# Projection bias by a TensorE product, slot gates in three places, and a last dispatch without warming products

### Which function is being tuned?

```python
x = x + cross_attention(layernorm(x), ctx, Wq, Wk, Wv, Wp, bp)
x = x + self_attention(layernorm(x), w_tor, b_tor, in_proj, out_w, out_b)
x = x + ffn(layernorm(x), expert_indices, expert_weights, w1, w2, bias)

# cross_attention ends in
out = softmax(scores + causal) @ v            # two heads of 64
return out @ Wp.T + bp
# ffn: token rows are sorted by expert
h = gelu(ragged_dot(xs, w1)); ys = ragged_dot(h, w2) * weight
return zeros.at[tok].add(ys) + bias
```

### What does the change do?

Three things change. The bias row is added to the first head's folded values by a product of the identity with `row_sb`, in the same PSUM accumulation as the values (probabilities divided by their sum add up to one); Pool's addition is gone, and VectorE's first residual step reads `x_sb`. The slot gates of each of the three groups are made at three places between turns and residuals in place of all at the end. The warming products between the last two gathers are gone, and the copy of the first gathered tile goes from VectorE to ScalarE.

```diff
-            g.tensor_tensor(xbp[:], x_sb[:], row_sb[:, 0, :].rearrange("p (o d) -> p o d", o=1).to_broadcast([128, S, D]),
-                            ALU.add).then_inc(s["xbp_done"], 1)
...
-                for t, lo, b in ((1, 0, GATHER_BANK[1]), (3, 4, GATHER_REST)):
+                for t, lo, b in ((0, 0, GATHER_BANK[0]), (1, 0, GATHER_BANK[1]), (3, 4, GATHER_REST)):
...
-                v.scalar_tensor_tensor(out=x1a[:, t], in0=bank[XO_BANK[t]][:, 0:D], scalar=rsum[:, t, 0:1], in1=xbp[:, t],
+                v.scalar_tensor_tensor(out=x1a[:, t], in0=bank[XO_BANK[t]][:, 0:D], scalar=rsum[:, t, 0:1], in1=x_sb[:, t],
...
-            dve.wait_ge(s["xbp_done"], 1)
...
-                for t in (0, 2, 3):
+                for t in (2, 3):
...
+                pe.wait_ge(s["rows_in"], 16)
+                pe.wait_ge(s["ident_done"], 1)
                 for t in (2 * i, 2 * i + 1):
-                    last = mm(bank[VP_BANK[i]][:, t % 2 * XH * D:(t % 2 + 1) * XH * D], ctx_sb[:, t], fold_sb[:].rearrange("p h d -> p (h d)"),
-                              start=True, stop=True)
+                    out_t = bank[VP_BANK[i]][:, t % 2 * XH * D:(t % 2 + 1) * XH * D]
+                    mm(out_t, ctx_sb[:, t], fold_sb[:].rearrange("p h d -> p (h d)"), start=True, stop=False, skip_group_check=True)
+                    last = mm(out_t[:, 0:D], ident[:], row_sb[:, 0, :], start=False, stop=True, skip_group_check=True)
...
             residual(0)
+            pe.wait_ge(s["gate_done"], 1)
+            slot_gates(0)
             residual(1)
             turn(2)
+            slot_gates(1)
             residual(2)
             residual(3)
-            pe.wait_ge(s["gate_done"], 1)
-            slot_gates(0, G * S)
+            slot_gates(2)
             keep_warm(LAST_WARM)
...
                 gather(t)
-                if t < S - 1:
+                if t < S - 2:
                     keep_warm(GATHER_WARM)
...
                     if e == 0:
-                        pe.wait_ge(s["xg_done"], 3)
-                        pe.wait_ge(s["xg_act"], 1)
+                        pe.wait_ge(s["xg_done"], 2)
+                        pe.wait_ge(s["xg_act"], 2)
```

More of the change, by code:

```diff
@@ L136, in perceiver_layer @@
         xnT = [None] + [sb(f"xnT{i}", [128, S, B]) for i in (1, 2)]
-        xbp = sb("xbp", [128, S, D])
         nscore = sb("nscore", [128, S, XH, B])
@@ L193, in perceiver_layer @@
         ident_zeroed ident_done  half_done ones_b_done tri_done iota_done eps_done
-        rstd_done idx_done mask_zeroed mask_done slot_done xbp_done tor_zeroed tor_done pick_done pickw_done
+        rstd_done idx_done mask_zeroed mask_done slot_done tor_zeroed tor_done pick_done pickw_done
         gate_done      qkv_done expr_done x2b_done fold_done vp_ps vp_done vp_late
@@ L284, in _ @@
             g.tensor_copy(idx_f[:], idx_sb).then_inc(s["idx_done"], 1)
-            pool.wait_ge(s["x_in"], 16)
-            pool.wait_ge(s["rows_in"], 16)
-            g.tensor_tensor(xbp[:], x_sb[:], row_sb[:, 0, :].rearrange("p (o d) -> p o d", o=1).to_broadcast([128, S, D]),
-                            ALU.add).then_inc(s["xbp_done"], 1)
             pool.wait_ge(s["pick_done"], TOPK)
@@ L825, in _, with slot_gates @@
                     bias_1(t + 1)
-            def slot_gates(n0, n1):
-                for n in range(n0, n1):
-                    k, t = n // S, n % S
+            def slot_gates(k):
+                for t in range(S):
+                    n = k * S + t
                     e0 = min(GROUPS[k][0], E - 3)
                     last = mm(bank[GATE_BANK][0:width(k), 3 * n:3 * n + 3], chunk(t, k), gate[:, t, e0:e0 + 3], start=True, stop=True)
-                if n1 == G * S:
+                if k == G - 1:
                     last.then_inc(s["gates_ps"], 1)
@@ L905, in hidden @@
                     if e == 0:
-                        pe.wait_ge(s["xg_done"], 3)
-                        pe.wait_ge(s["xg_act"], 1)
+                        pe.wait_ge(s["xg_done"], 2)
+                        pe.wait_ge(s["xg_act"], 2)
                     elif e == 4:
-                        pe.wait_ge(s["xg_act"], 2)
+                        pe.wait_ge(s["xg_act"], 3)
                     for c in range(FC):
```

### What does the profiler show before the change?

The page is one execution under the profiler, slowest core; times in us unless marked ns, Lnnn a source line. Parts: engine busy times, 40 slices in busy tenths (PEclk is TensorE's granted clock), DMA queues, the critical chain, the costliest instruction groups (busy, mean ns, idle before and its releaser), DMA issues.

```text
span 68.0 us, 1141 instructions
## 1 busy us (share of the span) xinstructions
PE 59.3 (87%) x368; PEld 47.5 (70%) x368; DVE 36.5 (54%) x133; ACT 24.1 (35%) x64; POOL 11.5 (17%) x43
## 2 busy tenths in 40 slices
PE   5999699979799959999798989999999999978600
PEld 1258356857446449999685569999999999877500
DVE  1006799689997998999978660011141011413610
ACT  0606067598135436400328216452250542300000
POOL 5871609103334000000025400000000000000000
PEclk9999999999999999999999999999999999999996
DMA  0799699999820000000000000000000000000023
GB/s 0 221 348 323 208 325 412 417 417 417 340 92 0 0 0 10 0 0 0 0 0 5 0 0 0 10 0 0 0 0 0 0 0 0 0 0 10 10 80 89
DMA packets 3240, 6.34 MB, mean 93 GB/s; under 512 B 416, under 2 KB 1696, under 8 KB 3232
## 3 DMA queue, kind: packets, MB, share of 16 engines
q1 hardware_dynamic: 2800, 5.71, 23.0%
q10 hardware_dynamic: 432, 0.52, 2.4%
HBM read 5.97 MB, written 0.26 MB: 92 GB/s over the span
## 4 chain that ended last, share of the span: by engine, by line
PE 56%; DVE 20%; DMA 10%; issue 5%; ACT 2%; ACTq 1%; DVEq 0%
PE bank L926 14%; PE bank L913 14%; DMA wvp_sb<-in_w_vp 10%; PE bank L938 4%; PE bank L886 3%; DVE qk L520 3%; DVE pv L585 3%; PE bank L862 3%; PE bank L726 3%; DVE sc L527 2%; PE bank L814 2%; PE bank L687 2%; PE bank L809 2%; PE bank L933 2%; PE bank L867 2%
## 5 line engine op out<-in xcount | busy, mean ns | idle before, releaser
L391 ACT ACTIVATE hid<-bank 128x336 f32<-128x336 f32 x16 | 7.2, 450 | 10.7 <-PE bank L913 9.6
L926 PE MATMUL bank<-hid,w_sb 128*128 128x168 f32 x64 | 10.5, 308 | 0.5 <-DVE yT L641 0.5
L641 DVE COPY yT<-bank 128x168 f32<-128x168 f32 x8 | 2.7, 333 | 14.8 <-PE bank L926 14.8
L913 PE MATMUL bank<-xg,w_sb 128*128 128x168 f32 x64 | 10.3, 308 | 0.2 <-issue 0.2
L926 PEld LDWEIGHTS bank<-hid,w_sb 128*128 128x128 f32 x64 | 9.4, 190 | 0.7 <-issue 0.7
L913 PEld LDWEIGHTS bank<-xg,w_sb 128*128 128x128 f32 x64 | 9.4, 190 | 0.4 <-issue 0.4
L302 POOL TENSOR_TENSOR rstd<-mv,half 128x1 f32<-128x1 f32 x4 | 2.2, 549 | 14.9 <-DVE mv L501 14.9
L691 PE MATMUL bank<-const-float32-0.0 128*32 128x512 f32 (+1 forms) x6 | 3.8, 807 | 0.8 <-PEq L1026 0.8
L862 PE MATMUL bank<-ident,pv 128*128 128x128 f32 x32 | 4.1, 275 | 0.0
L648 DVE TENSOR_TENSOR ys<-bank,slot_gate 126x512 f32<-126x512 f32 (+1 forms) x4 | 2.1, 554 | 3.5 <-PE bank L933 3.5
L862 PEld LDWEIGHTS bank<-ident,pv 128*128 128x128 f32 x32 | 3.9, 192 | 0.1
(11 more groups left out here) (121 smaller groups left out, 104.8 us busy)
## 6 DMA issues: line engine op xcount, KB each, us to landing
w_sb<-in_w SPq DMA_DIRECT2D x8, 512.0 KB, 10.8
row_sb<-in_rows SPq DMA_DIRECT2D x1, 384.0 KB, 7.3
ws_sb<-in_w_self SPq DMA_DIRECT2D x1, 320.0 KB, 6.5
ctx_sb<-in_ctxT SPq DMA_DIRECT2D x1, 256.0 KB, 3.2
xT_sb<-in_xT ACTq DMA_DIRECT2D x1, 256.0 KB, 4.5
x_sb<-in_x SPq DMA_DIRECT2D x1, 256.0 KB, 4.5
out<-acc SPq DMA_DIRECT2D x2, 128.0 KB, 2.7
wqk_sb<-in_w_qk ACTq DMA_DIRECT2D x1, 128.0 KB, 3.5
```

What stands on the lines that cost most here:

```text
L391: a.activation(hidr[:, e % 2, 2 * c:2 * c + 2], bank[HR_BANK[e % 2][c]][:, 0:2 * WIDE].rearrange("p (c n) -> p c n", c=2), ACT.Gelu).then_ ...
L641: v.tensor_copy(yT[:, :, e], bank[YT_BANK][:, 0:WIDE].rearrange("p (t n) -> p t n", n=CELL)).then_inc(s["yT_done"], 1)
L913: last = mm(bank[HR_BANK[e % 2][c // 2]][:, c % 2 * WIDE:(c % 2 + 1) * WIDE], w1_sb[:, e, c * 128:(c + 1) * 128], xg[:, e].rearrange("p t ...
L926: last = mm(bank[YT_BANK][:, 0:WIDE], w2_sb[:, e, c], hidr[:, e % 2, c], start=(c == 0), stop=(c == FC - 1))
```

### How long did it take before?

| what | before |
|---|---|
| median of the runs | 69.99 us |
| profiled execution | 69.84 us |
| span of the profile | 68.0 us |
| TensorE matmul busy | 59.3 us (87%) |
| VectorE busy | 36.5 us (54%) |
| ScalarE busy | 24.1 us (35%) |
| Pool busy | 11.5 us (17%) |
| mean granted TensorE clock | 0.991 |

### What did the forecast say?

With the clock granted in full almost throughout, the chain of waits, through TensorE alone after the weights land, was to decide: 69.99 + 0.88 (values) + 0.2 (slot gates) - 0.38 (last dispatch) = about 70.7 us, between 70.2 and 71.0.

### Faster or slower?

Slower: a run takes 3.3% more time than it did.

The change makes the kernel slower: 72.65 us median of 10 runs (72.31 to 73.02) against 70.56 of the kernel before in the same set (its first three runs gave 69.99), a ratio of 1.0328 with a 95% interval of 1.028 to 1.0377. Single executions of some kernels here, the kernel before among them, had a stretch of half the granted clock and took longer for it; a ratio compares the shorter executions of each kernel.

The account below looks back on a forecast made before the run.

Parts of the forecast that it names:

- the sum of the prediction: Whole kernel: 69.99 + 0.88 for values + 0.2 for slot gates - 0.38 for last dispatch, about 70.7 us.
- the rivals: Strongest faster end: added products hide behind ScalarE's and VectorE's probability work, only the dispatch counts, 69.6 us; chance of faster 0.14.
- A second term: Pool's bias addition: ended long before VectorE needed it, so its removal gives nothing back.
- The values: Value groups on TensorE: four identity products of 0.22 us, no gap to hide them, VectorE's late copy 0.88 us later.
- The slot gates: Before the third turn: first eight records, about 0.76 us, against about 0.55 us ScalarE had spare; some 0.2 us lost.
- The last dispatch: Before the experts: warming of 0.43 us goes, one VectorE copy moves to ScalarE, about 0.38 us comes back.

### Why the prediction failed

**The main cause of the outcome is not in the change's work but in its length.** The change puts 14 more instructions into TensorE's program. The closing code (the semaphore updates behind the kernel's last instruction) then starts 2.64 us behind the end of the span instead of 0.23 us, and the time outside the profiled span grows from 1.8 to 4.0 us. Shown from both sides: with TensorE's code 16 instructions shorter in a branch that is never taken, the changed kernel took 70.30 us in place of 72.65, a ratio to the kernel before of 1.002 (0.9984 to 1.0057); with 14 wait instructions added to that branch of the old kernel, the closing code began 2.70 us behind the span, and 3.8 to 4.0 us lay outside it in all four runs, against 1.7 to 1.9 in the 20 of the old kernel as it was. (Their median of 73.43 us also holds a lower clock, 0.97.) Sixteen instructions fewer in the old kernel moved nothing (ratio 0.9974, 0.9929 to 1.0019), so it is a step.

**The step that failed** is the sum of the prediction, which said 69.99 + 0.88 + 0.2 - 0.38 = 70.7 us. It carried the time from before to after by differences on the chain of waits alone, and so took what lies outside the span as fixed. That term was 1.8 us and became 4.0. The range, 70.2 to 71.0, and the rivals were drawn for the span only. A second term was put at nothing and was not: what Pool's addition costs VectorE (below). That the change is slower came out as forecast by luck: with the time outside back at 1.8 us, the changed kernel isn't slower clear of noise (1.002).

**The values: right in the profiled pair, not in every execution.** The prediction said that four identity products of 0.22 us each delay VectorE's late value copy by 0.88 us, with nothing to hide them, and that dropping Pool's addition gives nothing back. In the profiled pair (one execution of each kernel), from the first value product to VectorE's `take` behind that copy it was 2.59 us before and 3.48 after, 0.89 more; against the changed kernel with the addition put back on Pool, 0.75. But Pool's addition can cost VectorE time. In all four profiles that have it, a VectorE instruction beside it ended 0.02 to 0.05 us behind its end; in the two without it none was lengthened so. In the profile of the kernel before that lengthened one from 0.23 to 0.32 us; in the old kernel with the shorter branch another took 0.85 us instead of 0.23, on the chain; with the longer branch a pair took 1.38 instead of 0.29. The addition starts when `row_sb` lands, at 9.06 to 10.18 us, so the cost differs between executions. Against the one with 0.85, the changed kernel's `take` comes only 0.23 us later, both counted from VectorE's `nrstd`, which ends the first layer norm's statistics.

**The slot gates: the mechanism right, the size too small.** The first eight records of narrow products, put ahead of the third turn, were to delay it by 0.76 us, and as ScalarE's exponential behind it had 0.55 us to spare, 0.2 us was to be lost. Turn, copy and exponential did come onto the chain, and the stretch up to VectorE's exponential sums grew by 0.34 us. The turn was delayed by more than the products' own time: from the first turn's start to the third one's end it was 2.40 us before and 3.29 after, since the residual product right behind the narrow ones stands in the chain with 0.33 us instead of 0.22. Another 0.10 us was lost from there to the first gather.

**The last dispatch: right in sign, 0.30 us instead of 0.38.** The prediction said that of the warming of 0.43 us that goes, 0.38 come back. With the warming gone, VectorE's two copies after the third gather, 0.76 us together, hold back the first expert; the experts began 3.68 us after the first gather instead of 3.98.

**What the trace says of the late closing code.** The page lists packets of instructions on a queue of their own: five of 16 KB after, as before. The last of them started 0.12 us before the span's end in the kernel before and 0.11 us before it after, and took 1.27 and 1.29 us, so one is under way in both while the engines finish; the kernel before doesn't wait for it, since its closing code begins at 0.23 us. The Trainium skill, "Runtime: NRT & Kernel Launch", section "Instruction fetch mechanics", says that an engine's program is brought in blocks of 16 KiB, one after the other, and that a taken branch whose target is not in the window stalls for a fetch. The 16 KB packets agree with it, and so does the step between two code lengths 14 instructions apart. The same section of the Trainium skill calls the cost of crossing a block's boundary mostly hidden; if this is such a crossing, it cost 2.1 us here, and the measurement decides. That the wait is for such a block is argued, not shown: the packet seen lands 1.2 us behind the span's end, the closing code begins at 2.64, and no later packet is on record.

**Without the step, the change is about neutral in the timed runs.** Its chain is 0.9 us longer in the one pair of profiles, but the timed ratio with the branch shortened is 1.002 (0.9984 to 1.0057), less than those 0.9 us would give (1.3%). The spans listed with the timed runs agree: 14 runs of the kernel before with a mean clock of 0.98 or more spanned 67.9 to 68.8 us, median 68.35, and the ten of the changed kernel 68.2 to 68.9, median 68.45. So the pair of profiles sets a short execution of the one beside a long one of the other, and in the timed runs the span grew by about 0.1 us, not by the 0.7 of the forecast. That Pool's addition, which the change removes, makes up the difference fits the profiles; how much of it is not shown, since the timed runs leave no rows.

### What carries over to other kernels?

Compare the time outside the span before and after, first of all: when it moves, no row on the chain can explain it. In a kernel with a branch at its end, code that never runs moved the closing code by 2.4 us here, so a change that adds a few instructions should be timed again with that branch a little shorter or longer before its idea is judged. A product put into a stretch where its engine has no gap and the next engine waits for it costs its full time there (0.22 us each in the profiled pair). But one pair of profiles is one execution of each: look at the spans of the timed runs before a difference of their chains is called the change's, and ask what the work that goes had held up in other executions, above all where its start hangs on a transfer.

### What was not expected of the hardware?

- In all four profiles with Pool's addition (1.26 to 1.27 us), a VectorE instruction beside it lasted until 0.02 to 0.05 us behind its end: up to 0.85 us instead of 0.23, and 1.38 for a pair instead of 0.29.
- Fourteen instructions more on one engine, run or not, moved the start of the closing code from 0.23 to 2.64 or 2.70 us behind the span's end; 16 fewer in the old kernel left it at 0.23.
- A 128-column product right behind products of three columns took 0.33 us on the chain, and 0.22 us elsewhere.
